# Two of four matrix groups half an iteration behind the others, in the pseudo-inverse stage of an audio tower

**Trace summary.** How to read it: one execution, slowest core, us unless ns; L and a number is a source line. 1 busy time by engine, 2 the same in 40 slices (tenths; PEclk the granted TensorE clock), 3 DMA queues, 4 the chain that set the end, 5 groups by cost and what they waited for, 6 DMA issues and landing times. The chain is left out here.

```text
span 711.9 us, 39828 instructions
## 1 busy us (share of the span) xinstructions
PE 629.7 (88%) x17423; PEld 510.6 (72%) x17423; DVE 388.4 (55%) x1091; ACT 307.1 (43%) x598; POOL 407.7 (57%) x548
## 2 busy tenths in 40 slices
PE   1899999997778879989998897998999899999986
PEld 1688888874456556767877786786888778778764
DVE  4555555543443653377466656647555664674522
ACT  0355555544341333254364534616353462643332
POOL 3776666642873865386386657648565864763000
PEclk9999999999998996699899999989798999999999
DMA  2400000000000000000000000000000000000000
GB/s 58 132 13 12 10 10 10 2 3 2 5 4 5 4 4 4 3 5 4 7 12 4 5 15 4 6 14 4 4 4 15 5 4 15 5 4 10 6 11 12
DMA packets 8896, 8.07 MB, mean 11 GB/s; under 512 B 1677, under 2 KB 8229, under 8 KB 8741
## 3 DMA queue, kind: packets, MB, share of 16 engines
q1 hardware_dynamic: 6916, 3.09, 1.7%
q0 software_dynamic: 672, 2.12, 1.1%
q10 hardware_dynamic: 1152, 0.53, 0.3%
HBM read 4.26 MB, written 1.48 MB: 8 GB/s over the span
## 5 line engine op out<-in xcount | busy, mean ns | idle before, releaser
L432 POOL TENSOR_TENSOR T<-Q,W 64x368 f32<-64x368 f32 x192 | 184.4, 960 | 21.9 <-POOL T L429 16.2
L429 POOL TENSOR_TENSOR T<-Q,W 128x368 f32<-128x368 f32 x96 | 92.8, 967 | 154.9 <-issue 94.9
L769 DVE SCALAR_TENSOR_TENSOR P<-T,bank 128x368 f32<-128x368 f32 x192 | 97.5, 534 | 129.9 <-POOL T L432 62.6
L602 ACT ACTIVATE hT<-bank,b_sb 128x360 f32<-128x360 f32 x128 | 71.4, 561 | 171.2 <-PE bank L897 168.5
L897 PE MATMUL bank<-P 46*46 46x46 f32 x6144 | 96.6, 215 | 33.1 <-DVE P L769 20.0
L897 PEld LDWEIGHTS bank<-P 46*46 46x46 f32 x6144 | 85.3, 128 | 54.8 <-issue 48.8
L577 ACT ACTIVATE Q<-P 64x368 f32<-64x368 f32 x192 | 97.6, 508 | 59.2 <-DVE P L769 51.5
L897 PE MATMUL bank<-w_sb,hT 128*128 128x128 f32 x768 | 115.6, 306 | 5.2 <-DVE acc L863 3.6
L897 PEld LDWEIGHTS bank<-w_sb,hT 128*128 128x128 f32 x768 | 103.1, 213 | 12.2 <-issue 8.4
L760 DVE SCALAR_TENSOR_TENSOR W<-Q,bank 128x368 f32<-128x368 f32 x192 | 95.0, 532 | 30.2 <-ACT Q L577 17.3
L897 PEld LDWEIGHTS bank<-W 46*46 46x46 f32 x6144 | 82.3, 125 | 39.7 <-issue 38.2
(11 more groups left out here) (123 smaller groups left out, 707.9 us busy)
## 6 DMA issues: line engine op xcount, KB each, us to landing
w_sb<-in_L_ffn_w POOLq DMA_DIRECT2D x2, 1024.0 KB, 7.5
pat<-in_x SPq DMA_DIRECT2D x24, 60.0 KB
out<-outb SPq DMA_DIRECT2D x24, 60.0 KB
wqkv_sb<-in_L_attn_w_qkv ACTq DMA_DIRECT2D x1, 192.0 KB, 2.6
band<-scratch SPq DMA_DIRECT2D x2, 66.1 KB
cn<-in_consts ACTq DMA_DIRECT2D x1, 72.0 KB, 1.9
tokw_sb<-in_L_tok_W ACTq DMA_DIRECT2D x1, 64.0 KB, 2.8
tokb_sb<-in_L_tok_b ACTq DMA_DIRECT2D x1, 64.0 KB, 3.8
```

The lines of the kernel that those rows point to most:

```text
L429: ins = pool.tensor_tensor(out=T[g], in0=Q[g], in1=W[g], op=ALU.add)
L432: ins = pool.tensor_tensor(out=T[g][to, :, :], in0=Q[g][fro, :, :], in1=W[g][fro, :, :], op=ALU.add)
L602: act.activation(hT[e % 2][f][:, 0:BT], bank[5 + f][:, 0:BT], ACT.Relu, bias=b1_sb[:, 2 * e + f:2 * e + f + 1]).then_inc(s_hT, 1)
L769: dve.scalar_tensor_tensor(out=P[g], in0=T[g], scalar=T_OUT, in1=squared(g), op0=ALU.mult, op1=ALU.subtract).then_inc(s_p[g], 1)
```

**Old kernel.**

| | us |
|---|---|
| median of 3 runs | 710.81 (707.58 to 713.1) |
| the profiled execution | 713.8 |
| its span | 711.9 |
| first stage, 0 to 167.2 | 167.2 |
| blocks 0 to 7 of the middle, 167.2 to 654.1 | 486.9 |
| blocks 8 and 9 (tail), 654.1 to the end | 57.8 |

**Reference program.**

```python
h = patches(x) @ W + b                                  # 64 x 45 x 128
attn2 = softmax(q_l @ k_l.T)
out   = attn1 @ (moore_penrose_pinv(attn2, 6 iterations) @ (attn3 @ v)) + conv(v)
h = h + attention(layernorm(h))                         # with the attention's own norm and residual
...
logits = x @ gate_w + gate_b ; weights = softmax over the best 2 of 8
h_e = relu(x @ w1[e] + b1[e]) ; y_e = h_e @ w2[e] + b2[e]    # hidden width 256
h = h + sum_e weights[e] * y_e                          # x = layernorm(h)
```

**Patch.**

- Groups 0 and 1 lead (`LEAD`), groups 2 and 3 trail by one point (`TRAIL`): `step_of` gives for a block, point and group the block, iteration and half that the group has there. A trailing group's last half of a block stands at point 0 of the next block.
- PE squares groups 0 and 2 together and then 1 and 3; at every point one of each pair is in its first half, the other in its second. Each group has semaphores of its own (`s_pp`, `s_ww`).
- DVE takes the groups in the order 0, 2, 1, 3 at every point, each with the half it is in. POOL makes T of two groups a point instead of four every second point. ACT makes Q of two groups a point, one point ahead of its use, ahead of the experts' `relus` of the point.
- The halves are swapped by ACT for all groups, and by POOL for none.
- A block has 12 points instead of 13. `results` is split in two parts, for the leading and the trailing groups, and stands at points 0 and 1 of the next block, in bank 4 instead of bank 0; `attention_out` follows at point 1, and the steps behind it, and the experts' steps, move by up to two points. The `second_half` of an iteration's first P waits until `results` has read the old one. The next block's first P (`next_p`) is made one group a point, at points 4 to 7.
- The 26 dummy matmuls of `warm` are gone.

The diff, cut to its core:

```diff
-WARM_A, WARM_B, WARM_C = 1, 5, 1
+WARM_A, WARM_B = 1, 5
-POINTS = 13
+POINTS = 2 * ITERS
+LEAD, TRAIL = (0, 1), (2, 3)
...
-        UPS = {0: 0, 1: 1, 2: 2, 4: 3, 6: 4, 7: 5, 8: 6, 10: 7}
-        DOWNS = {2: 0, 3: 1, 5: 2, 6: 3, 8: 4, 9: 5, 11: 6, 12: 7}
+        UPS = {0: 0, 1: 1, 3: 2, 4: 3, 6: 4, 7: 5, 8: 6, 9: 7}
+        DOWNS = {2: 0, 4: 1, 5: 2, 7: 3, 8: 4, 9: 5, 10: 6, 11: 7}
+        def step_of(blk, j, g):
+            t = blk * POINTS + j - (g in TRAIL)
+            return (t // POINTS, t % POINTS // 2, t % 2) if 0 <= t < BLOCKS * POINTS else None
...
+            def linear_term(blk, k, g):
+                n = blk * ITERS + k
+                pool.wait_ge(s_qs[g], n + 1)
+                pool.wait_ge(s_w[g], n + 1)
+                wait(pool, s_p[g], n)
+                pool.tensor_tensor(out=T[g], in0=Q[g], in1=W[g], op=ALU.add).then_inc(s_t[g], 1)
...
+            def scaled(blk, k, g):
...
+                for to, fro in swaps:
+                    ins = act.activation(Q[g][to, :, :], (P if k else P0)[g][fro, :, :], ACT.Copy, scale=T_IN)
+                ins.then_inc(s_qs[g], 1)
...
                 for j in range(POINTS):
-                    if j % 2 == 0 and j < 2 * ITERS and blk < BLOCKS:
-                        scaled(blk, j // 2)
+                    for g in range(NG):
+                        step = step_of(blk, j + 1, g)
+                        if step and step[2] == 0:
+                            scaled(step[0], step[1], g)
                     if d is not None and j in UPS:
                         relus(d, UPS[j])
...
+            def second_half(blk, k, g):
                 n = blk * ITERS + k
+                dve.wait_ge(s_t[g], n + 1)
+                dve.wait_ge(s_ww[g], n + 1)
+                if k == 0:
+                    wait(dve, s_r, 2 * blk - (g in LEAD))
...
+                    for g in (0, 2, 1, 3):
+                        step = step_of(blk, j, g)
+                        if step:
+                            (second_half if step[2] else first_half)(step[0], step[1], g)
...
                     if c is not None:
-                        if j == 2:
+                        if j == 1:
+                            attention_out(c)
+                        elif j == 3:
                             h1(c)
                             third_stats(c)
...
-            def warm():
-                for _ in range(WARM_C):
-                    mm(bank[5][:, :], ident, w1_sb[:, 0:2, :].rearrange("p e f -> p (e f)"))
...
                 for j in range(POINTS):
-                    if blk < BLOCKS:
-                        if j == 2 * ITERS:
-                            results(blk)
-                        else:
-                            for h in range(2):
-                                (w_squares if j % 2 else p_squares)(blk, j // 2, h)
+                    for pair_of in ((0, 2), (1, 3)):
+                        squares([(g, step_of(blk, j, g)) for g in pair_of if step_of(blk, j, g)])
+                    if c is not None and j < 2:
+                        results(c, j)
                     if d is not None and j in DOWNS:
                         down(d, DOWNS[j])
                     if d is not None and j in UPS:
                         up(d, UPS[j])
-                    if blk < 2:
-                        warm()
```

More of the change, by code:

```diff
@@ L241, in tower @@
         s_p = [sem(f"s_p{g}") for g in range(NG)]
-        s_pp = [sem(f"s_pp{h}") for h in range(NG // 2)]
+        s_pp = [sem(f"s_pp{g}") for g in range(NG)]
         s_w = [sem(f"s_w{g}") for g in range(NG)]
@@ L245, in tower @@
         s_t = [sem(f"s_t{g}") for g in range(NG)]
-        s_ww = [sem(f"s_ww{h}") for h in range(NG // 2)]
+        s_ww = [sem(f"s_ww{g}") for g in range(NG)]
         s_r, s_o = sem("s_r"), sem("s_o")
@@ L411, in _, with next_p @@
             pool.partition_all_reduce(den2[:, :], den[:, :], 128, RMAX).then_inc(s_den2, 1)
[L413 to L429, removed]
-                    else:
[L431 to L435, removed]
+            def next_p(blk, g):
+                lo, hi = blk * SLOTS + CUT[g], blk * SLOTS + CUT[g + 1]
+                pool.tensor_tensor(out=P0[g], in0=gram[:, lo:hi, DH:NY],
+                                   in1=lamc[:, 0:1].unsqueeze(2).broadcast_to([128, hi - lo, NS]),
+                                   op=ALU.mult).then_inc(s_p0[g], 1)
+            def linear_term(blk, k, g):
[4 more added lines that the diff above has]
+                pool.tensor_tensor(out=T[g], in0=Q[g], in1=W[g], op=ALU.add).then_inc(s_t[g], 1)
             def root2(blk):
@@ L563, in first_p @@
                                    scale=lamc[:, 0:1]).then_inc(s_p0[g], 1)
-            def scaled(blk, k):
+            def scaled(blk, k, g):
                 n = blk * ITERS + k
[L568 to L580, removed]
+                if k == 0:
+                    act.wait_ge(s_p0[g], blk + 1)
+                else:
+                    act.wait_ge(s_p[g], n)
+                wait(act, s_t[g], n)
+                for to, fro in swaps:
+                    ins = act.activation(Q[g][to, :, :], (P if k else P0)[g][fro, :, :], ACT.Copy, scale=T_IN)
+                ins.then_inc(s_qs[g], 1)
             def xn_out(blk):
@@ L609, in _ @@
             first_p()
+            for g in LEAD:
+                scaled(0, 0, g)
             for blk in range(BLOCKS + 2):
@@ L1084, in results @@
                             h = 2 * g + a
[L1085 removed]
+                            dst = bank[4][lo:hi, g * SL * DH:(g + 1) * SL * DH].rearrange("p (u a n) -> p u a n", u=UN, a=2)
                             ins = mm(dst[:, :, a, :], bands[lo:hi, h, :],
```

125 lines of the change are left out of this document (54 added, 71 removed).

**Estimate beforehand.** PE's instruction supply, 3.90 us per 252 instructions, was taken as the bound near the broken loop: 167.2 + (45.6 + 1) + (53.4 + 1) + 6 x (57.4 + 1) + 32.0 + 28.9 = 679.5 us span, so 678 us, range 663 to 700.

**After the run.** New time over old: 0.962, so faster.

The changed kernel takes 688.0 us (median of 4, 680.0 to 691.0), the kernel before 709.3 beside it: 0.962 of it, 95% interval 0.952 to 0.972. The forecast was 678, the range 663 to 700. The profiled execution took 685.3 us with a span of 683.5 (679.5 forecast).

The account below looks back on a forecast made before the run.

Parts of the forecast that it names:

- the loop through DVE's P: Iterations of the kernel before: PE waits 20.0 us behind DVE's P, which waits 62.6 us for POOL's adds.
- Rival A: Blocks 0 to 7: supply is no bound, stalls are a by-product of the old loop; about 608 us, chance 0.05.
- the forecast's period: PE in blocks 0 to 7: each block of 252 instructions takes 3.90 us to arrive; bounds 3.77 and 4.01.
- rival B: Blocks 0 to 7: each instruction block still takes 4.20 us as other waits fill in; about 704 us, chance 0.06.
- rival C: Without dummies the clock falls in blocks 0 and 1 and stays low with the experts; 735 us, chance 0.05.
- a sign for B: Expert blocks at 60 us and over, with PE waiting for DVE or ACT.
- tail: Blocks 8 and 9 after the middle: 32.0 us for block 8 and 28.9 for block 9.
- the carrying over of the span: From span to time: 1.9 us above span and 3.0 above the median, as profiled before; 679.5 + 1.9 - 3.0 = 678.
- the 57.4 taken: Each block with experts: 14.71 instruction blocks at 3.90 us, before the 1 us added.
- no price: Blocks 0 and 1: at 1.2 GHz a squaring takes at most 3.44 us, under the 3.96 its instructions take to arrive.
- 14.71 instruction blocks: Each block with experts: 3,708 PE instructions, counted in instruction blocks of 252.
- Block 8's term: Block 8: 448 more instructions, 6.9 us of supply, 2.8 covered by its first two ups; 27.9 + 4.1 = 32.0 us.

Follow-up runs that it names:

- e10: Changed kernel with the offset taken back, POOL swapping halves again and pairs 0,1 and 2,3; 714.75 us, 1.007 of the kernel before.
- e5: Changed kernel, offset kept, with POOL swapping the halves of the odd groups again in its order; 699.07 us, a single run.
- a_after: The changed kernel again, unedited, on another chip; 691.69 us, 0.972 of the kernel before.
- e1: Changed kernel with 16 small products (64 PE instructions) added behind each point of blocks 0 and 1; 716.3 us, a single run.
- e2: Changed kernel with one dummy matmul back at each of the 24 points of blocks 0 and 1; 689.24 us, a single run.
- e9: Changed kernel with 14 dummy matmuls, one behind each half of the results in blocks 2 to 8; 700.99 us, 0.982 of the kernel before.
- e7: Kernel before without its 26 dummy matmuls, nothing else; 712.79 us beside 712.88, 1.010 of the kernel before.
- e6: Changed kernel without the offset, keeping pairs (0, 2) and (1, 3) and DVE's order; 751.43 us, a single run.
- e8: Changed kernel without PE's always fulfilled first wait ahead of its waits on constants; 676.65 us, 0.950 of the kernel before.
- e12: e8 with one more PE wait left out for each pair of groups, covered by the trailing group's wait; 674.81 us, 0.946 of the kernel before.

**Why the prediction was right, and by how much it was off.**

**The mechanism held.** The bound moved from the loop through DVE's P to PE's instruction supply, as the prediction said: the wait behind P went from 20.0 us to 0.7, the stalls every 252 instructions grew to 42.6, the counts of a block are the forecast ones (2,951 of 2,944 in block 0, 3,467 of 3,448 in block 1, some 3,710 of 3,708 with experts), and taking back the offset brought back the wait and the time (e10, with e5 beside it). That the stalls are supply is shown by the landing of the transfers, not only by the counts. Rival A fell: it had 58 us for blocks 0 and 1, which take 98.8, and busying POOL with 21.7 us more leaves them as they are (e5). Blocks 0 to 7 take 455.4 us for 113.8 instruction blocks of 252 (28,676 in the windows), 4.00 us each: between the forecast's period and rival B's 4.20; rival C came true in its premise (0.52 and 0.58 in blocks 0 and 1), but the blocks with experts hold 0.94 to 0.97, block 7 excepted. Blocks 2 and 7 stand over 60 us, which the prediction named as a sign for B, but PE waits for no other engine there.

The rule of the Trainium skill that the prediction weighed, "Runtime: NRT & Kernel Launch", section "Instruction fetch mechanics", has the crossing from one block of 256 instructions to the next mostly hidden. The block's size is confirmed by the 42 gaps at one place of the count; the hiding fails at these 42 of the 114 crossings in blocks 0 to 7, with 39.6 us. Here the measurement decides.

**The sum, term by term.** In the profiled execution, against the forecast:

| | forecast, us | measured, us |
|---|---|---|
| first stage | 167.2 | 168.8 |
| blocks 0 and 1 | 101.0 | 98.8 |
| blocks 2 to 7 | 350.4 | 356.6 |
| tail | 60.9 | 59.3 |
| span | 679.5 | 683.5 |

In the first row 1.3 of the 1.6 us are the mark: PE's first squaring stood at 168.5 before. That the sum is off by only 4 us is in part luck, as the terms' errors have both signs.

The rest of the 10 us between 678 and 688 is the carrying over of the span: the profiled execution of before lay 3.0 above the median of its runs, that of after 2.7 below, 5.7 together, which no term could tell ahead.

**The mis-sized term** is the 1 us that the prediction added to each block with experts for places where PE isn't quick enough, "between nothing and the 2.5 us". It is the clock. In 30 blocks with experts (the six of the changed kernel, a_after, e1, e2 and e5) the length follows 56.1 us + 0.40 us for each half-clock us, with a correlation of 0.91. That it is not the other way round, stalls that stretch a block and lower the clock, shows in PE's own times: over the 30 blocks its busy time grows by 0.39 us for each half-clock us (correlation 0.99), while its idle time, 2.0 to 6.0 us, doesn't follow it (0.07). The changed kernel has 47.7 half-clock us in its six blocks, 8.0 a block: 3.2 us instead of 1, against a base 1.3 us lower than the 57.4 taken. Block 7 shows it best: a clock of 0.84 over 64.9 us is 20.5 half-clock us, 56.1 + 8.2 = 64.3. The prediction had said why: these points are just quick enough at full clock, 4.40 us of work in 4.46 us of supply; at half clock the work is the longer of the two. It then priced lower clock by the trace of before, where the loop hid part of it.

The five kernels of that fit have 44 to 85 half-clock us in blocks 2 to 7, and two executions of the same kernel 47.7 and 65.0: a spread of up to 16 us, by this fit, that no term of the sum could have told ahead. What makes the clock dip in the blocks with experts stays open; e9 shows only that dummies at their start don't prevent it.

**Smaller points.** The price of the period: 3.90 us held where the clock is half (blocks 0 and 1: 98.8 us for 6,418 instructions, 3.88 for 252, the start's 3.7 us of waits included), and is 3.8 for 256 in the fit without half clock (56.1 us for 3,800, waits included). POOL's saving of 91 us was 94, and worth nothing in blocks 0 and 1 (e5). The lower clock without the dummies was "no price" there, as e7 agrees; their return costs 4.7 us in blocks 0 and 1 (e2). Two figures of the prediction are miscounted: 14.71 instruction blocks at 4.20 us exceed its 57.4 us by 4.4 us, not 2.5, and 4.20 is 8% above 3.90, not 7%. The forecast doesn't hang on them, but the first would have put the range's upper end some 11 us higher. Block 8's term, which the prediction worked out by supply and cover, lies within the tail's 1.6 us.

**What to carry to other kernels.**

When an engine waits for nothing that the profile shows, count its instructions between such waits: equal counts point to the supply of instructions, and the landing of the instruction transfers, set beside the ends of these waits, settles it. Then time is won by fewer instructions, waits included, and by keeping every other wait out of the way. Cutting a loop open by an offset pays only down to the next bound (here 19 us of waits went and 16 us of others came); what it saves on an engine off the path (here POOL in blocks 0 and 1) is worth nothing. An engine that is brought close to two bounds at once, supply and execution, makes the time sensitive to the clock, so a forecast needs a term for it.

**What was not expected of the hardware.**

- An instruction transfer of 16.4 KB for each 256 PE instructions, one after the other: each of the 42 long gaps of PE ends 1.2 to 1.6 us after one has landed.
- Half clock was not seen to cost in blocks 0 and 1 (PE works 3.0 us of each 3.6 to 4.0 at 0.50; e7: 119.3 us at 0.51 and 0.59, 121.7 with the dummies), and costs 0.40 us for each us in blocks with experts.
- Which partition halves a run of small products reads and writes matters: with pairs that both cross the halves or both don't (e6), 1,538 matmuls keep PE busy 57.7 us, 37.5 ns each; with one of each (e10) 1,536 take 35.1, 22.8 ns each, both at 0.51 to 0.52 of the clock. By the code neighbouring products then go through four combinations of the half read and the half written instead of two; that this is the reason was not tried apart and is not shown.
- Some 59 wait instructions a block that wait for nothing or for what another wait covers, all on PE, went with some 15 us of 690, part of it by the clock (e8, e12); by their place in the stream alone it would be, by estimate, 59 x 14.8 ns x 8 = 7 us. The other 8 us are not shown to be theirs.
